# The front and the self attention of a decoder layer as one block, in the order of need

**Profiler page.** How to read it: one execution, slowest core, us unless ns; L and a number is a source line. 1 busy time by engine, 2 the same in 40 slices (tenths; PEclk the granted TensorE clock), 3 DMA queues, 4 the chain that set the end, 5 groups by cost and what they waited for, 6 DMA issues and landing times. The chain is left out here.

```text
span 774.7 us, 16512 instructions
## 1 busy us (share of the span) xinstructions
PE 687.8 (89%) x5708; PEld 510.6 (66%) x5708; DVE 606.1 (78%) x1487; ACT 566.1 (73%) x868; POOL 347.0 (45%) x350
## 2 busy tenths in 40 slices
PE   5449799999999999999999586999699999999993
PEld 3216566766666766666777434888677888888882
DVE  6527587888887888887887688887676888888887
ACT  4438678878877878877855357999478888888881
POOL 0307477766777766777788422223200222220200
PEclk9758999999999999999999878999879999999997
DMA  3199999999999999999990200000000000100001
GB/s 119 61 384 397 392 366 360 376 383 367 384 382 362 372 385 368 380 383 366 371 383 20 82 1 0 3 0 1 1 1 27 5 25 27 27 27 27 0 1 54
DMA packets 34129, 148.55 MB, mean 192 GB/s; under 512 B 5851, under 2 KB 13327, under 8 KB 17679
## 3 DMA queue, kind: packets, MB, share of 16 engines
q1 hardware_dynamic: 23743, 79.52, 26.5%
q10 hardware_dynamic: 10320, 68.16, 23.8%
HBM read 75.17 MB, written 72.49 MB: 191 GB/s over the span
## 5 line engine op out<-in xcount | busy, mean ns | idle before, releaser
L368 POOL TENSOR_SCALAR neg<-neg,nmax 128x512 f32<-128x512 f32 x128 | 214.2, 1674 | 124.2 <-DVE nmax L493 121.1
L493 DVE CUSTOM_DVE_ANT_0 neg<-psum,bd 128x512 f32<-128x512 f32 x256 | 175.3, 688 | 76.8 <-PE psum L575 68.9
L422 ACT ACTIVATE staged<-psum 128x1024 f32<-128x1024 f32 x121 | 124.3, 1027 | 63.1 <-PE psum L563 49.5
L429 ACT ACTIVATE probT<-psum 128x512 f32<-128x512 f32 x256 | 150.7, 596 | 18.0 <-PE psum L583 15.5
L583 PE MATMUL psum<-ident,neg 128*128 128x128 f32 x1024 | 155.7, 275 | 1.9 <-POOL neg L368 1.7
L583 PEld LDWEIGHTS psum<-ident,neg 128*128 128x128 f32 x1024 | 127.8, 141 | 29.9 <-issue 7.9
L575 PE MATMUL psum<-ksz,qus 128*128 128x512 f32 x256 | 137.3, 537 | 4.2 <-DVE nmax L493 4.2
L1257 DVE TENSOR_TENSOR hl<-hf,hh 128x512 fp32r<-128x512 f32 x128 | 93.0, 758 | 22.0 <-ACT hh L1213 22.0
L1209 ACT ACTIVATE hf<-psum,b 128x512 f32<-128x512 f32 x128 | 88.5, 691 | 22.9 <-PE psum L1352 13.6
L1213 ACT ACTIVATE hh<-psum,b 128x512 fp32r<-128x512 f32 x128 | 87.5, 684 | 0.0
L563 PE MATMUL psum<-pos,qvs 32*128 32x512 f32 x256 | 65.8, 525 | 19.5 <-ACT staged L422 11.2
(11 more groups left out here) (169 smaller groups left out, 1176.1 us busy)
## 6 DMA issues: line engine op xcount, KB each, us to landing
bd_rows<-staged SPq DMA_DIRECT2D x64, 1026.0 KB, 5.7
bd<-bd_rows ACTq DMA_DIRECT2D x64, 1024.0 KB, 7.2
bd_rows<-staged SPq DMA_DIRECT2D x64, 64.1 KB, 5.5
w<-in_w SPq DMA_DIRECT2D x16, 256.0 KB, 2.9
out<-final SPq DMA_DIRECT2D x4, 256.0 KB, 2.0
wst<-in_wst SPq DMA_DIRECT2D x1, 520.0 KB, 6.9
xr<-in_x ACTq DMA_DIRECT2D x2, 256.0 KB, 4.2
xr<-in_x SPq DMA_DIRECT2D x2, 256.0 KB, 4.0
```

The costliest lines, as they stand in the source:

```text
L368: pool.tensor_scalar(neg[:, n % NEGS, :], neg[:, n % NEGS, :], nmax[:, n % NEGS:n % NEGS + 1], None, ALU.subtract).then_inc(s_sub, 1)
L422: act.activation(staged[:, 2 * hp:2 * hp + 2, r, 1:ROW], psD, ACT.Copy).then_inc(s_row, 1)
L429: act.activation(probT[:, blk % 2, n % 4, :, :], psT[n % 2].rearrange("p (j i) -> p j i", j=QB), ACT.Exp, scale=-1.0).then_inc(s_exp, 1)
L493: v.tensor_tensor_reduce(neg[:, n % NEGS, :], psA[n % 2], bd[:, h % RING, n % QB, :], -SCALE, HUGE, ALU.add, ALU.min, nmax[:, n % NEGS:n % ...
```

**Starting point.**

- time before, median of 3 runs (lowest to highest): 777.16 us (773.82 to 777.28)
- the profiled execution: time / span: 776.79 us / 774.7 us
- TensorE (PE) busy / VectorE (DVE) / ScalarE (ACT) / GpSimd (POOL): 687.8 / 606.1 / 566.1 / 347.0 us
- device memory, read / written: 75.17 / 72.49 MB
- `bd_rows` written / read back, 64 heads each: 1,026 KB / 1,024 KB per head

**Reference program.**

```python
xn = (x - mu) * rsqrt(var + EPS) * gamma + beta
q, k, val = heads(xn @ Wq + bq), heads(xn @ Wk + bk), heads(xn @ Wv + bv)   # 16 heads of 8
p = heads(sinusoidal_encodings(512, 128) @ Wpos)
AC = einsum('bihd,bjhd->bhij', q + u, k)
BD = relative_shift(einsum('bihd,jhd->bhij', q + v, p))
attn = softmax((AC + BD) / sqrt(128))
out = einsum('bhij,bjhd->bihd', attn, val) @ Wf + bf
# x = layernorm(x + out); then cross attention and a mixture of 8 experts, each with a layernorm behind it
```

**Patch.** Front and self attention become one block. Row tiles 0 to 3 go ahead: their statistics, normalisation (VectorE), transposes and the first stack come first, then early row pairs 0 to 7; the other 12 tiles are normalised on GpSimd, and their transposes, the positions of groups 1 to 3 and all values are interleaved with the early row pairs. The first reads stand in ScalarE's order behind the early pairs that don't wait on a write. The number of early row pairs stays 14. The buffers of the front lie in slots 2 to 4 of `bd`, its results in five PSUM banks of the attention. `wst` and `wposC` are laid out by partition on the host, so that each load is contiguous in a partition.

```diff
-        with ExitStack() as ca:
...
-            with nc.Block() as block:
...
+        xh = bd[:, 4, :, :].rearrange("p r (a d) -> p (r a) d", d=D)
+        posh = bd[:, 3, :, :].bitcast(F32R)
+        wposc = bd[:, 2, 0, :].rearrange("p (g r) -> p g r", g=HG)
+        peT = bd[:, 2, 1, :]
...
+        POS_BANK = 0, 0, 1, 0
+        X_BANK = 1, 1, 0, 1
+        V_BANK = psA[0], psA[1], psG, psO
...
+                def load_x(q):
+                    sp.dma_start(x[:, 4 * q:4 * q + 4, :],
+                                 t["x"][q].rearrange("(p t) d -> p t d", t=QB)).then_inc(x_in[q], 16)
+
+                load_x(0)
+                sp.dma_start(ident[:], t["ident"]).then_inc(id_in, 16)
+                sp.dma_start(wst[:], t["wst"]).then_inc(w_in, 16)
+                load_x(2)
+                for dst, src in ((wv[:], t["wv"]), (bvb[:], t["bv"].to_broadcast([P, P]))):
+                    sp.dma_start(dst, src).then_inc(v_in, 16)
+                sp.wait_ge(padz, 1)
...
+                    if g == 0:
+                        pool.wait_ge(ve, b + 1)
...
+                pool.memset(epsc[:], EPS).then_inc(epsm, 1)
+                pool.memset(staged[:, :, :, 0:1], 0.0).then_inc(padz, 1)
                 pool.memset(ksz[:].bitcast(F32), 0.0).then_inc(kz_zero, 1)
                 pool.memset(vz[:], 0.0).then_inc(zeroed, 1)
                 pool.wait_ge(zeroed, 1)
                 pool.memset(vz[:, :, :, :, HD:HD + 1], 1.0).then_inc(zeroed, 1)
+                pool.wait_ge(epsm, 1)
+                pool.wait_ge(padz, 1)
                 pool.wait_ge(kz_zero, 1)
                 pool.wait_ge(zeroed, 2)
+                pool.wait_ge(rs, 2)
+                for i in range(QB, NT):
+                    pool.tensor_scalar(xh[:, i, :], x[:, i, :], mv[:, i, 0:1], rstd[:, i:i + 1],
+                                       ALU.subtract, ALU.mult).then_inc(xhp, 1)
+                pool.wait_ge(xhp, NT - QB)
                 for h in range(4):
                     key_band(0, h)
...
-                for m, (made, kind, it, bank) in enumerate(FIRST_STACKS):
+                def first_high(m):
+                    made, kind, it, bank = FIRST_STACKS[m]
                     high(m, made, kind, it % HG, bank)
-                    if m == 2:
-                        row_pair(0)
-                for n in range(2, EARLY, 2):
-                    row_pair(n)
-                for h in range(2):
-                    read(h)
+
+                def pos_high(g):
+                    act.wait_ge(pp, g + 1)
+                    act.activation(posh[:, g, :], psA[POS_BANK[g]], ACT.Identity, scale=lom[:, 1:2]).then_inc(ph, 1)
+
+                def rows_T(q):
+                    act.wait_ge(tp, q + 1)
+                    act.activation(xnT[:, q * S:(q + 1) * S].rearrange("e (p t) -> e t p", t=QB),
+                                   psA[X_BANK[q]].rearrange("e (t p) -> e t p", t=QB), ACT.Identity,
+                                   bias=gb[:, 1:2], scale=gb[:, 0:1]).then_inc(xe, 1)
+
+                def root(n, tiles):
+                    act.wait_ge(stat, tiles.stop)
+                    act.activation(rstd[:, tiles], mv[:, tiles, 1], ACT.Sqrt, bias=epsc[:, 0:1]).then_inc(sq, 1)
+
+                for dst, src, done in ((lom[:], t["lom"], pos_in), (gb[:], t["gb"], id_in), (peT, t["peT"], pos_in),
+                                       (wposc, t["wposC"], pos_in)):
+                    act.dma_start(dst, src).then_inc(done, 16)
+                for q in (1, 3):
+                    act.dma_start(x[:, 4 * q:4 * q + 4, :],
+                                  t["x"][q].rearrange("(p t) d -> p t d", t=QB)).then_inc(x_in[q], 16)
+                act.wait_ge(epsm, 1)
+                act.activation(rstd[:, 0:1], epsc[:], ACT.Sqrt).then_inc(warm, 1)
+                act.wait_ge(warm, 1)
+                root(1, slice(0, QB))
+                act.wait_ge(id_in, 32)
+                rows_T(0)
+                act.wait_ge(pos_in, 16 * 3)
+                pos_high(0)
+                act.wait_ge(bs, 5)
+                first_high(0)
+                root(2, slice(QB, NT))
+                row_pair(0)
+                row_pair(2)
+                first_high(1)
+                row_pair(4)
+                first_high(2)
+                row_pair(6)
+                first_high(3)
+                first_high(4)
+                pos_high(1)
+                read(0)
+                read(1)
+                pos_high(2)
+                row_pair(8)
+                pos_high(3)
+                row_pair(10)
+                for q in range(1, B):
+                    rows_T(q)
+                read(2)
+                act.wait_ge(pl, HG)
+                read(3)
+                row_pair(12)
                 for s in range(N + LAG):
...
-                    if s in (0, 2):
-                        read(s // 2 + 2)
...
-                for m, (made, kind, it, bank) in enumerate(FIRST_STACKS):
+                def first_stack(m):
+                    made, kind, it, bank = FIRST_STACKS[m]
                     stack(m, kind, it, bank)
-                for n in range(1, EARLY, 2):
+
+                def pos_low(g):
+                    v.wait_ge(ph, g + 1)
+                    v.tensor_tensor(pos[:, g, :], psA[POS_BANK[g]], posh[:, g, :].bitcast(F32),
+                                    ALU.subtract).then_inc(pl, 1)
+
+                def sums(q):
+                    v.wait_ge(x_in[q], 16)
+                    for i in range(QB * q, QB * q + QB):
+                        v.bn_stats(st[:, i, :], x[:, i, :]).then_inc(ss, 1)
+
+                def means(tiles):
+                    v.wait_ge(ss, tiles.stop)
+                    for i in range(tiles.start, tiles.stop):
+                        v.bn_aggr(mv[:, i, :], st[:, i, :]).then_inc(stat, 1)
+
+                def inverse(n, tiles):
+                    v.wait_ge(sq, n)
+                    v.reciprocal(rstd[:, tiles], rstd[:, tiles]).then_inc(rs, 1)
+
+                def early_row_pair(n):
                     row_pair(n, psum[:, 2:4, :])
+
+                sums(0)
+                means(slice(0, QB))
+                inverse(1, slice(0, QB))
+                v.wait_ge(rs, 1)
+                for i in range(QB):
+                    v.tensor_scalar(xh[:, i, :], x[:, i, :], mv[:, i, 0:1], rstd[:, i:i + 1],
+                                    ALU.subtract, ALU.mult).then_inc(xhs, 1)
+                v.wait_ge(w_in, 16)
+                v.wait_ge(pos_in, 16 * 3)
+                v.tensor_tensor(bias[:, :, 0:1], wst[:, :, 2 * P:2 * P + 1], wst[:, :, 2 * P + 3:2 * P + 4],
+                                ALU.add).then_inc(bs, 1)
+                v.tensor_tensor(bias[:, :, 1:2], wst[:, :, 2 * P:2 * P + 1], wst[:, :, 2 * P + 2:2 * P + 3],
+                                ALU.add).then_inc(bs, 1)
+                v.tensor_copy(bias[:, :, 2:3], wst[:, :, 2 * P + 1:2 * P + 2]).then_inc(bs, 1)
+                v.wait_ge(bs, 3)
+                v.tensor_scalar(biasm[:, :, 0:2], bias[:, :, 0:2], lom[:, 0:1], None, ALU.mult).then_inc(bs, 1)
+                v.tensor_scalar(biasm[:, :, 2:3], bias[:, :, 2:3], lom[:, 1:2], None, ALU.mult).then_inc(bs, 1)
+                for q in range(1, B):
+                    sums(q)
+                pos_low(0)
+                means(slice(QB, NT))
+                first_stack(0)
+                inverse(2, slice(QB, NT))
+                early_row_pair(1)
+                early_row_pair(3)
+                first_stack(1)
+                early_row_pair(5)
+                first_stack(2)
+                early_row_pair(7)
+                first_stack(3)
+                first_stack(4)
+                pos_low(1)
+                pos_low(2)
+                early_row_pair(9)
+                pos_low(3)
+                early_row_pair(11)
+                v.wait_ge(v_in, 32)
+                for q in range(B):
+                    v.wait_ge(vp, q + 1)
+                    v.tensor_tensor(v_all[:, 4 * q:4 * q + 4, :],
+                                    V_BANK[q].rearrange("p (t d) -> p t d", t=4),
+                                    bvb[:].rearrange("p (a d) -> p a d", a=1).to_broadcast([P, 4, D]),
+                                    ALU.add).then_inc(ve, 1)
+                early_row_pair(13)
                 for s in range(N + 4 + LAG + 6):
...
                         pe.wait_ge(s_stk, used)
+                        pe.wait_ge(ve, 3)
...
                     if hp == 0 and r == 0:
+                        pe.wait_ge(pl, min(it, HG - 1) + 1)
                         pe.wait_ge(s_stk, 1 if it == 0 else 4 if it == 1 else stack_no(it - 2, FOR_BD) + 1)
...
+                    if n < 2:
+                        pe.wait_ge(ve, n + 1)
...
+                    if blk == 0:
+                        pe.wait_ge(ve, B)
...
-                for kind, it, bank in ((FOR_Q, 0, psG), (FOR_K, 0, psA[1]), (FOR_Q, 1, psO)):
-                    project(kind, it, bank)
-                for n in range(EARLY):
```

(102 more changed lines are left out.)

**Effect.** Faster: a run takes 1.6% less time than it did.

The changed kernel took 764.40 us (median of 4 runs, 761.57 to 764.77) against 777.22 us for the kernel before: ratio 0.9836, 95% interval 0.9811 to 0.9862, so 12.8 us or 1.6% less, clear of the noise. The forecast was 762.5 us with a range of 757 to 769.

What follows compares the result with a forecast made beforehand. TensorE was taken to pace the unit loop (48.38 of 50 us busy), transfers close behind, so an earlier loop start sets the gain: about 14 us at the first negation, 777.2 - 14.5 giving about 762.5 us, range 757 to 769.

Steps and rivals of the forecast that it cites:

- the end of the first stack: Front: only four tiles precede the first stack, so it ends at about 15.5 us against 25.3.
- the first write: Front: the first head's write goes out near 20.7 us, 14 earlier than the 34.68 us before.
- The reads: Ahead of the unit loop: reads of shifted rows go out near 27 us, some 20 earlier, and land near 36.
- the right waits: Before the first content matmul: turning tiles 4 to 15, four value products and pairs 8 to 13; first negation at 42 to 43 us.
- the sum: Whole kernel: first negation moves from 56.33 to 42.5, about 14 us; then 777.2 - 14.5 is about 762.5 us.
- The small terms: Start and loop: closing part of the lull may give up to 2 us; slower clock or more waits may take as much.
- The lull of the kernel before at 80 to 90 us: Unit loop, TensorE busy 6.26 of 10 us: part may close as transfers lead by more, worth up to 2 us.
- The stages behind the attention: After the unit loop: these stages don't change, so the gain at the start reaches the end.
- The fear of a slower clock at the start: Sparse start: a slower granted clock, or a few more waits, may take up to 2 us.

**Why the prediction was right.**

**The main cause.** The kernel became 12.8 us faster because the first negation, with which the unit loop begins, starts at 43.51 instead of 56.33 us, 12.8 us earlier, and the loop keeps its length: 363.6 us from first to last negation against 364.6. TensorE is busy for 96.75 of 100 us in the steady loop, so what starts earlier ends earlier. Delaying the loop of the changed kernel by 5.8 us of statistics that nothing reads moved its last negation by 4.5 to 5.3 us.

That start and time agree to 0.1 us is luck. In a second profiled execution of the changed kernel the first negation came at 45.6 us, 10.7 us earlier than before; the last came 13.8 us earlier in the one and 13.0 us in the other. In five profiled executions with the reads issued early (these two, and one each with the old weight layouts, with the delay and with three of four value products left out) the first negation stands between 42.9 and 50.7 us, and the loop takes 361.7 to 364.9 us.

**The front.** The prediction put the end of the first stack at about 15.5 us and the first write at 20.7, because only four row tiles precede them. They came at 14.78 and 20.66 us; the second was met so closely by luck, since the runs with this front sent the first write between 20.1 and 22.0 us. The new front is the larger part by the medians: the changed kernel with its first reads put back to their old place was still 8.3 us faster than the kernel before (766.40 against 774.71 us; 5 to 11 us by the interval of the ratio). No run separated joining the two blocks from letting four tiles go ahead, so how the 8.3 us divide between these is open.

**The reads.** They were forecast to leave near 27 and land near 36 us; they left at 27.13 and landed at 36.1. Their share is about 5 us (1 to 8 us by the intervals), and only on top of the new front. Little of it lies in the start: with the reads put back the first negation came 3.1 or 1.0 us later than in the two profiled executions of the changed kernel, the last 7.4 or 6.6 us later, and TensorE idled in the loop again (busy for 6.21 of 10 us at 76.6 to 86.6 us). Moved forward alone in the kernel before, they gave nothing (776.88 against 774.71 us, ratio 1.0032, interval 0.9991 to 1.0073): the first negation stayed at 56.18 us, because head 3's write, sharing the transfers with the reads, landed after 11.8 instead of 6.1 us, and the last early pairs waited for its slot. In the changed kernel the same write took 11.9 us, but the turning of row tiles 4 to 15 and the value products fill that time. The Trainium skill, "DMA: Bandwidth & Descriptors", section "Issuing engines are not separate DMA queues", says that transfers of all issuing engines run on the same 16 DMA engines and interleave; these landings agree with it.

**What the loop waits for now.** The prediction said that after the change the loop waits not for the read but for the turned rows, the value products and pairs 8 to 13, behind writes that free the slots of `staged`, and put the first negation at 42 to 43 us. It was 43.51 us, with the first read ready 7.4 us ahead, and 45.6 us in the second execution: the right waits, sized about 1 and 3 us too low against the 42.5 us of the sum. Which of these holds it was not resolved there, and a first guess afterwards, that the value products do, fell: without three of the four the first negation came at 42.94 us, not near 40 (with part of the miss due to a granted clock of 0.50 at 20 to 43 us, against 0.85). Head 3's write, the read of head 3 and pair 12 form a second path that ends within about 1 us of the first.

**The small terms.** The lull of the kernel before at 80 to 90 us (TensorE busy for 6.26 of 10 us) was said to be worth up to 2 us at most. It closed (10.00 of 10 us), but the changed kernel has a thinner stretch soon after its start (8.43 of 10 us at 50 to 60 us, at a granted clock of 0.66), and the loop shortened by 1.0 us in all (by 2.3 us in the second execution). The stages behind the attention were taken as unchanged; from last negation to end they took 355.3 against 353.8 us in the profiled executions (762.4 - 407.1, 774.7 - 420.9). So 12.8 + 1.0 - 1.5 is the 12.3 us between the two spans. The 1.5 us lie within what executions of one kernel differ by: in the second one the same stages took 351.2 us (759.1 - 407.9), at a granted clock of 0.98 in the 20 us behind the last negation, against 0.83 in the first and 0.91 before. The sum itself (777.2 - 14.5, which is 762.7 and not 762.5) put the gain 1.7 us too high, mostly in the start, where about 14 us were forecast and 12.8 came.

The fear of a slower clock at the start came out the other way: the granted clock was 0.89 at 20 to 50 us after, against 0.50 at 30 to 60 us before, where TensorE had been busy for 13.47 of 30 us. The gain does not hang on it: in the second execution that clock was 0.70, and with the old weight layouts 0.65, and these two executions took 760.89 and 764.09 us.

**The weight layouts** were left out of the sum, rightly: with the old layouts the changed kernel took 760.97 us, beside 761.38 us with the new on the same chip.

**What to carry to other kernels.**

When a loop that one engine fills follows a serial front, ask what its first unit needs and do only that first; then read the gain from the start of the first unit and the end of the last, in more than one execution, not from busy shares. A wait that ends last often has another one close behind it: moving reads forward paid about 5 us once other work covered the write they delayed, and nothing before that.

**What the runs showed of the hardware that was not expected.**

In the changed kernel a 1,026 KB write landed after 11.9 us with two reads issued around it, and a 1,024 KB read after 9.0 us; with its first reads put back to their old place the same write, with no read beside it, took 5.8 us, and the read 5.4. One subtract-and-multiply of a 128x128 tile took 792 ns (median) on GpSimd and 342 ns on VectorE. And the front is not the same from execution to execution: in two profiled executions of the changed kernel, the first operation on the stack weights, which waits for the loads, began at 9.05 and 10.62 us, the first write went out at 20.66 and 21.31 us, and the first negation came at 43.5 and 45.6 us; from 20 to 50 us the granted clock was 0.89 and 0.70.
